# A four-stage transformer block: front rebuilt, norms in groups, batch 0 prepared in the feed-forward

**Profile.** The page is one execution under the profiler, slowest core; times in us unless marked ns, Lnnn a source line. Parts: engine busy times, 40 slices in busy tenths (PEclk is TensorE's granted clock), DMA queues, the critical chain, the costliest instruction groups (busy, mean ns, idle before and its releaser), DMA issues.

```text
span 868.5 us, 12007 instructions
## 1 busy us (share of the span) xinstructions
PE 743.7 (86%) x3761; PEld 584.0 (67%) x3764; DVE 605.3 (70%) x1128; ACT 415.8 (48%) x817; POOL 311.1 (36%) x356
## 2 busy tenths in 40 slices
PE   2704647379999999899998999989999999999997
PEld 2502333367776778667776687767888888888886
DVE  4896962666696676966779688777666666666665
ACT  1203324257665667557675566544434434434332
POOL 3054201655595565945579366630000000000000
PEclk9865868699999999999999999999999999999999
DMA  7413000000000000000000100012433233343321
GB/s 261 156 48 97 2 0 24 1 0 2 0 1 1 13 0 0 0 12 0 0 0 0 37 1 1 6 36 75 140 128 118 94 127 115 97 127 111 100 91 49
DMA packets 25117, 44.90 MB, mean 52 GB/s; under 512 B 2752, under 2 KB 9728, under 8 KB 24832
## 3 DMA queue, kind: packets, MB, share of 16 engines
q1 hardware_dynamic: 23552, 43.98, 15.6%
q10 hardware_dynamic: 1536, 0.56, 0.2%
HBM read 43.35 MB, written 1.18 MB: 51 GB/s over the span
## 4 chain that ended last, share of the span: by engine, by line
PE 66%; DVE 21%; issue 5%; ACT 4%; DMA 2%; SPq 1%; POOL 1%; DVEq 0%; ACTq 0%
PE ps L788 13%; PE ps L790 13%; PE ps L789 13%; PE ps L940 4%; PE ps L942 3%; PE ps L941 3%; PE ps L1002 3%; PE ps L1014 3%; DVE nmx L1410 3%; PE ps L1072 3%; DVE paT_lo L1320 2%; PE ps L1048 2%; DMA w2f<-in_w2T 1%; DVE qf L1487 1%; DVE XN L1202 1%
## 5 line engine op out<-in xcount | busy, mean ns | idle before, releaser
L788 PE MATMUL ps<-lnT_hi,W_hi 128*128 128x512 f32 x272 | 106.0, 390 | 0.0
L790 PE MATMUL ps<-lnT_hi,W_lo 128*128 128x512 f32 x272 | 105.8, 389 | 0.0
L789 PE MATMUL ps<-lnT_lo,W_hi 128*128 128x512 f32 x272 | 105.8, 389 | 0.0
L524 POOL TENSOR_TENSOR pa<-pa,rin 128x384 f32<-128x384 f32 (+1 forms) x64 | 62.6, 978 | 119.3 <-DVE rin L1428 119.2
L732 ACT ACTIVATE aT_hi<-aT 128x512 fp32r<-128x512 f32 x68 | 43.0, 632 | 109.3 <-DVE aT L1353 109.3
L619 ACT ACTIVATE paT_hi<-ps 128x512 fp32r<-128x512 f32 x112 | 62.8, 597 | 67.7 <-PE ps L1072 67.5
L625 ACT ACTIVATE pa<-ps,nbq,qsc 128x384 f32<-128x384 f32 (+1 forms) x128 | 91.9, 730 | 5.3 <-DVE nbq L1417 5.3
L1320 DVE TENSOR_TENSOR paT_lo<-ps,paT_hi 128x512 fp32r<-128x512 f32 x112 | 73.3, 679 | 17.1 <-ACT paT_hi L619 17.0
L1320 DVE TENSOR_TENSOR aT_lo<-aT,aT_hi 128x512 fp32r<-128x512 f32 x68 | 47.1, 693 | 47.2 <-ACT aT_hi L732 47.2
L1596 DVE TENSOR_TENSOR hT<-hT,cb 128x512 f32<-128x512 f32 x64 | 44.2, 691 | 41.1 <-ACT hT L726 38.2
L1410 DVE TENSOR_REDUCE nmx<-ps 128x2 f32<-128x768 f32 (+1 forms) x64 | 69.2, 1082 | 1.9 <-PE ps L1063 1.9
(11 more groups left out here) (239 smaller groups left out, 1864.3 us busy)
## 6 DMA issues: line engine op xcount, KB each, us to landing
cb<-c_rows SPq DMA_DIRECT2D x64, 256.0 KB, 3.5
kst<-in_experts SPq DMA_DIRECT2D x34, 384.0 KB, 3.0
stag<-in_wq SPq DMA_DIRECT2D x2, 1024.0 KB, 8.4
stag<-in_wo SPq DMA_DIRECT2D x2, 1024.0 KB, 5.5
X<-in_x SPq DMA_DIRECT2D x4, 256.0 KB, 4.8
ctxT<-in_ctxT_in SPq DMA_DIRECT2D x1, 1024.0 KB, 12.5
ctx_sb<-in_ctx_in SPq DMA_DIRECT2D x1, 1024.0 KB, 15.4
ctB<-in_ctxT_in SPq DMA_DIRECT2D x4, 256.0 KB, 2.5
```

Of the source, the lines that this page charges most:

```text
L524: nc.gpsimd.tensor_tensor(pa[:, s, i, 0:n], pa[:, s, i, 0:n], rin[:, s, i:i + 1].to_broadcast([P, n]), ALU.mult).then_inc(pn_done, 1)
L788: mm(out, lhs[0], rhs[0], start=start, stop=False)
L789: mm(out, lhs[0], rhs[1], start=False, stop=False)
L790: return mm(out, lhs[1], rhs[0], start=False, stop=stop)
```

**Timings so far.**

| what | value |
|---|---|
| median of 3 runs (lowest, highest) | 872.11 us (869.91, 873.2) |
| the profiled execution: its own time, its span | 870.35 us, 868.5 us |
| mean granted TensorE clock | 0.947 |
| busy over the span: PE, DVE, ACT, POOL | 86%, 70%, 48%, 36% |
| PE busy in 40 to 60, 60 to 80, 80 to 100 us | 5.11, 5.39, 12.97 us of 20 |
| PE busy in 120 to 140, 160 to 180, 200 to 220 us | 10.74, 10.60, 19.75 us of 20 |
| POOL busy in 40 to 60, 60 to 80, 80 to 100 us | 8.60, 12.11, 7.18 us of 20 |

**Task.**

```
x: (4, 256, 256) f32;  ctx: (4, 256, 256);  mask: (4, 256)
x += tanh(g_xattn[0]) * attn0(layernorm(x), ctx, mask)     # one head of 256, softmax over 256 keys
x += tanh(g_ffn[0])   * ffn0(layernorm(x), w1, w2, w3)     # rows rounded to 255 levels, weights to -1, 0, 1
x += tanh(g_xattn[1]) * attn1(layernorm(x), ctx, ...)      # 16 query heads, 4 key heads of 128, keys: 256 ctx + 256 own, causal
x += tanh(g_ffn[1])   * moe(layernorm(x), ...)             # 32 experts, 6 of them per row, and 2 shared ones

def ffn0(x, w1, w2, w3):            # q(): round rows by 127 / max|row|; t(): round weights by 1 / mean|w|, clip to -1..1
    h = silu(q(x) @ t(w1).T) * (q(x) @ t(w3).T)            # 256 -> 704
    return q(h) @ t(w2).T                                  # 704 -> 256
def attn1(x, ctx, ...):
    q, k, v = x @ wq, x @ wk, x @ wv;  kc, vc = ctx @ wk_ctx, ctx @ wv_ctx
    q, k, kc = rms_norm(q), rms_norm(k), rms_norm(kc);  q, k = rope(q), rope(k)
    ...                                                    # softmax(q [kc k]^T) [vc v], then @ wo
```

**Modification.** The first and second norm go in groups of rows, so that the variance powers of one group run beside the rows of another. The scores of the first attention come ahead of the sums of the feed-forward's weights, and those weights are loaded ahead of ctx. ScalarE rounds the weights, VectorE clips them. wq and wo are loaded whole, once; ScalarE makes the high parts in eight chunks, GpSimd the low parts. VectorE rounds all rows for the up-projections and the hidden rows; GpSimd takes the rounding constant off the hidden rows. The keys and values of batch 0 from ctx are made while the rows are quantised, its own rows are normed and turned during the feed-forward, and its own keys and values come with the last two tiles. The other batches' norms come during the preparation of the attention. In the steady loop the keys' rotation and norm go by halves, the rotation first.

```diff
 sync:
-            for n in range(4):
-                if n:
-                    sp.wait_ge(stag_split, n)
...
-                sp.dma_start(dst, src).then_inc(stag_loaded, 16)
+            sp.dma_start(wq_raw[:, :, :], wq.rearrange("(k p) n -> p k n", p=P)).then_inc(s_wq, 16)
+            sp.dma_start(wo_raw[:, :, :], wo.rearrange("(h p) n -> p h n", p=P)).then_inc(s_wo, 16)
 gpsimd:
+            for t in range(T):
+                whole_hidden(t)          # hq = hid - MAGIC, 704 elements
+                if t == 3:
+                    norm_power(0, 2, 5)
+                if t < 4:
+                    split_chunk(t)       # low part of 1024 elements of wq or wo
+                elif t == 4:
...
+                else:
+                    split_chunk(t - 2)
 scalar:
+            for i, w in enumerate((w1f, w3f, w2f)):
+                nc.scalar.activation(w[:, :, :], w[:, :, :], ACT.Identity, bias=magic[:, 0:1], scale=wscale[:, i:i + 1]).then_inc(w_round, 1)
+            high_chunk(0)
...
-                nc.scalar.activation(sil[:, s, 0:BANK], ps[:, 3 * s, :], ACT.Silu, scale=dq1[:, t:t + 1])
-                nc.scalar.activation(sil[:, s, BANK:HID], ps[:, 3 * s + 2, 0:HT], ACT.Silu, scale=dq1[:, t:t + 1]).then_inc(sil_done, 1)
+                nc.scalar.activation(sil[:, s, :], psf[:, at:at + HID], ACT.Silu, scale=dq1[:, t:t + 1]).then_inc(sil_done, 1)
 tensor:
+            first_key(0, ctxT[:, 0], 1, 0)
+            first_key(1, ctxT[:, 0], 1, 1)
+            first_key(0, ctxT[:, 0], 3, 2)
+            first_key(1, ctxT[:, 0], 3, 3)
...
-            for t in range(T):
-                turn_hidden(t)
+            for t in range(T + 1):
                 if t + 2 < T:
                     up(t + 2)
-                down(t)
-            pe.wait_ge(x2_done, T)
-            transposes(2 * T, XN)
+                if t:
+                    if t == 6:
+                        pe.wait_ge(hqT_moved, 5)
+                        turn_rows(2 * T, 0, 6)
+                    turn_hidden(t - 1)
+                    if t == 7:
+                        pe.wait_ge(hid_done, 7)
+                        first_key(2, lnB, 0, 0)
+                        first_key(3, lnB, 0, 1)
+                    if t == 8:
+                        first_key(2, lnB, 2, 2)
+                        pe.wait_ge(hid_done, 8)
+                        first_key(3, lnB, 2, 3)
+                    down(t - 1)
 vector:
+            v.wait_ge(rstd_ready, 3)
+            normalise_rows(0, 4)
+            scales(0, 4)
+            v.wait_ge(rstd_ready, 4)
+            normalise_rows(4, 8)
+            scales(4, 8)
+            trio = ((w1f, w1q), (w3f, w3q), (w2f, w2q))
+            for i, (w, q) in enumerate(trio):
+                v.wait_ge(w_round, i + 1)
+                nc.vector.tensor_scalar(q[:, :, :], w[:, :, :], MAGIC, -1.0, ALU.subtract, ALU.max).then_inc(w_clip, 1)
...
+            v.wait_ge(qs_ready, 2)
             for t in range(T):
-                last = nc.vector.tensor_scalar(big[:, t, :], XN[:, t, :], qs[:, t:t + 1], MAGIC, ALU.mult, ALU.add)
-            chain(last)
-            for t in range(T):
-                nc.vector.tensor_scalar(xq[:, t, :], big[:, t, :], MAGIC, None, ALU.subtract).then_inc(xq_done, 1)
+                nc.vector.tensor_scalar(XN[:, t, :], XN[:, t, :], qs[:, t:t + 1], MAGIC, ALU.mult, ALU.add).then_inc(x_round, 1)
+            whole_rows(0, 4)
+            value_low(0, 2)
+            whole_rows(4, 8)
+            value_low(1, 3)
+            for i, (w, q) in enumerate(trio):
+                v.wait_ge(w_clip, i + 1)
+                last = nc.vector.tensor_scalar(q[:, :, :], q[:, :, :], 1.0, None, ALU.min)
+            last.then_inc(wq_ready, 1)
```

More of the change, by code:

```diff
@@ L73, in build @@
         place(0)
+        wq_at = nc.sbuf_base
         wq_p = pair("wq", [P, KD, NH * DH])
         place(192)
+        wo_at = nc.sbuf_base
         wo_p = pair("wo", [P, NH, D])
+        wq_raw = over("wq_raw", [P, KD, NH * DH], wq_at + 16384)
+        wo_raw = over("wo_raw", [P, NH, D], wo_at + 16384)
         place(0)
@@ L199, in build, with row, over_next @@
             pen = kt2_flat[:, 3 * T * (E + 2):3 * T * (E + 2) + T * NGRP].rearrange("p (t g) -> p t g", t=T)
+        def row(at):
+            spot = [at]
+            def over_next(name, shape, dt=F32, size=4):
+                a = over(name, shape, spot[0], dt)
+                n = size
+                for d in shape[1:]:
+                    n *= d
+                spot[0] += -(-n // 32) * 32
+                return a
+            return over_next
+        ctxT = over("ctxT", [P, B, KD, M], bat_at)
+        ctx_sb = over("ctx_sb", [P, B, 2, D], kst_at)
+        lay = row(kst_at + 8192)
+        w1f, w3f = [lay(name, [P, KD, HID]) for name in ("w1f", "w3f")]
+        XN = lay("XN", [P, T, D])
+        lay = row(v_at)
+        pT = lay("pT", [P, 2, T * P])
+        madd = lay("madd", [P, B * M])
+        cs = lay("cs", [P, 2, 2, DH])
+        ones = lay("ones", [P, P])
+        gate_sb = lay("gate_sb", [P, KD, E])
+        mrow = lay("mrow", [P, B * M], U8, 1)
+        big = over("big", [P, T, D], q_at)
+        w2f = over("w2f", [P, HC, D], qt_at)
+        lay = row(pa_at)
+        w1q, w3q = [lay(name, [P, KD, HID], BF16, 2) for name in ("w1q", "w3q")]
+        w2q = lay("w2q", [P, HC, D], BF16, 2)
+        xqT = lay("xqT", [P, KD, T * P], BF16, 2)
+        hq = lay("hq", [P, 2, HID], BF16, 2)
+        hqT = lay("hqT", [P, 2, HC, P], BF16, 2)
+        sil = lay("sil", [P, 2, HID])
+        xq = over("xq", [P, T, D], pa_at + 2 * 2816 + 3072 + 4096 + 2816 + 3072, BF16)
+        hid = lay("hid", [P, 2, HID])
+        wsum, wmean, wnorm, wscale = [lay(name, [P, 3]) for name in ("wsum", "wmean", "wnorm", "wscale")]
+        tgw = lay("tgw", [P, 1])
+        magic = lay("magic", [P, 1])
+        valid = lay("valid", [P, B])
+        mx, nb, sm, co, amax, qs, dq1, dq3, ha, hs, hc = [
+            lay(name, [P, T]) for name in ("mx", "nb", "sm", "co", "amax", "qs", "dq1", "dq3", "ha", "hs", "hc")]
         ps = es.enter_context(nc.psum_tensor("ps", [P, 8, 512], F32))
+        psf = ps[:, :, :].rearrange("p a n -> p (a n)")
         s_x = [sem(f"x_loaded{b}") for b in range(B)]
         s_ctx = sem("ctx_loaded")
+        s_ctxT = sem("ctxT_loaded")
+        s_wq = sem("wq_loaded")
+        s_gate = sem("gate_weights_loaded")
+        s_wo = sem("wo_loaded")
         s_msk = sem("mask_loaded")
@@ L321, in build, with chunk @@
         block = es.enter_context(nc.Block())
+        def chunk(parts, c):
+            if c < 4:
+                return [w[:, :, c * 512:(c + 1) * 512] for w in parts[0]]
+            return [w[:, 4 * (c - 4):4 * (c - 3), :] for w in parts[1]]
+        SIDES = (((0, 512, 0), (512, HID, 512)), ((0, 320, 704), (320, HID, 1024)))
         UB = 2 * NG
@@ L456, in _ @@
             last.then_inc(consts_made, 1)
[L458 to L471, removed]
@@ L472, in _, with whole_hidden @@
-            ln_power(2)
+            pool.wait_ge(s_gate, 16)
+            chain(nc.gpsimd.tensor_scalar(gate_p[0][:, :, :], gate_sb[:, :, :], 1.0, 1.0, ALU.mult, ALU.mult))
+            nc.gpsimd.tensor_tensor(gate_p[1][:, :, :], gate_sb[:, :, :], gate_p[0][:, :, :].bitcast(F32), ALU.subtract).then_inc(gate_split, 1)
+            norm_power(0, 4, 3)
+            norm_power(4, 8, 4)
+            def whole_hidden(t):
+                s = t % 2
+                pool.wait_ge(hid_round, t + 1)
+                if t >= 2:
+                    pool.wait_ge(hqT_done, t - 1)
+                nc.gpsimd.tensor_scalar(hq[:, s, :], hid[:, s, :], MAGIC, 1.0, ALU.subtract, ALU.mult).then_inc(hq_done, 1)
@@ L494, in attention @@
                         nc.gpsimd.tensor_tensor(q2[:, :, h:DH], q[:, :, 0:h], bc(SW[:, 0, t, h:DH], REP, h), ALU.mult).then_inc(qt_done, 1)
-                    if j == UB - 3 and new:
+                    if j == UB - 3 and not old:
+                        pool.wait_ge(k_ssq, 4)
+                        key_scales(2, 4).then_inc(krs_ready, 1)
+                    if j == UB - 3 and new and old:
                         bn = b + 1
@@ L547, in split_expert @@
                 nc.gpsimd.tensor_tensor(parts[1][:, 0, :], W[:, e, :], parts[0][:, 0, :].bitcast(F32), ALU.subtract).then_inc(w_split, 1)
+            for t in range(T):
[5 more added lines that the diff above has]
+                elif t == 4:
+                    pool.wait_ge(k_ssq, 2)
+                    chain(key_scales(0, 2))
+                    k4 = kst[:, 0:2, :].rearrange("p c (g d) -> p (c g) d", d=DH)
+                    pool.wait_ge(k_moved, 2)
+                    chain(nc.gpsimd.tensor_tensor(k4, k4, krs[:, 0:2 * NG].unsqueeze(2).to_broadcast([P, 2 * NG, DH]), ALU.mult))
+                elif t == 5:
+                    nc.gpsimd.tensor_tensor(k4, k4, bc(nw[:, 1, :], 2 * NG), ALU.mult).then_inc(kf_ctx, 1)
+                else:
+                    split_chunk(t - 2)
+            for n in (6, 7):
```

(222 more changed lines are left out.)

304 lines of the change are left out of this document (132 added, 172 removed).

**Forecast.** Ahead of the steady loop, one chain crossing the engines was taken to bound the kernel, not any one engine. Gains of 13 and 32 us sum to 45, less 5 for waits: 832 us, between 816 and 850.

**Outcome.** The edit saved 4.9% of the run time.

The changed kernel takes 829.3 us (median of 4 runs, 828.28 to 829.56). The kernel before took 872.22 us beside it. The ratio is 0.9511, with a 95% interval from 0.9493 to 0.9528: 43 us or 4.9% less.

What follows compares the result with a forecast made beforehand.

Steps and rivals of the forecast that it cites:

- two large steps: Start to first up-projection, 13 us earlier; from there to the first row maximum, 32 us less; 45 us in sum.
- Up to the up-projections: Stretch before the feed-forward: first up-projection at 61 us instead of 73.67, 13 earlier.
- 5.0 for the norm: Normalising eight rows before the up-projections: from 8.53 us to some 3.5, as no split runs there.
- 4.6 for the rounding: Rounding eight rows before the up-projections: from 8.06 us to some 3.5, as no split runs there.
- 6 for the weights: Before the up-projections: scores ahead of the weight sums, and weights rounded by ScalarE, give about 6 us more.
- 4 given back: Before the up-projections: rounding by VectorE, clips and value rests take some 4 us back.
- From there to the first maximum: First up-projection to the second attention's first row maximum: 67 us instead of 99.4, 32 less.
- a rounding that each hidden tile loses to GpSimd: Feed-forward: each of eight row tiles hands one rounding from VectorE to GpSimd; no separate size given.
- GpSimd's shorter splits: Feed-forward: the splits should mostly end before VectorE's next rounding; no separate size given.
- the last value tile: Batch 0's key and value tiles move into the feed-forward; the last value tile 47 us behind the first up-projection.
- the first maximum came 24.8 behind that: After batch 0's last value tile: first row maximum put 20 us behind it, 67 in all from the first up-projection.
- The 5 us taken off for waits left out: Whole sum: 5 us taken off the 45 us gain for waits the forecast leaves out, giving 832 us.

**Why the prediction came out as it did.**

The time, 829.3 us, lies within the range and close to the 832 us forecast. Its two large steps were off by 7 and 14 us, in opposite directions, and largely cancelled: that the total came so close is in part luck.

**The main cause.** Of the 43 us, 38 came ahead of the steady loop (the first row maximum of the second attention at 134.80 us and not at 172.95), and three parts of the change account for most of these: the weights off the way to the first addition, GpSimd's splits off VectorE's norm and rounding, and batch 0 under the feed-forward. No single part carries them. Undone alone in the changed kernel, the new treatment of the feed-forward's weights cost 8.5 us (838.24 us). Putting the preparation of batch 0 behind the feed-forward again cost 9.3 us (838.29 us), a part of it because GpSimd's splits then met seven of the eight hidden roundings. Done alone in the kernel before, taking GpSimd's splits away from VectorE gave 11.8 us (860.09 us). Together that is about 30 us at most. That the three parts add up was not tried.

The steady loop was 3.1 us shorter in the traces. No run isolates why. Its keys' rotation and norm now go by halves, and TensorE's waits for the normed keys fell, but other waits moved too. The views of waits of TensorE (engine, line, waited for: us in total, times, longest us) show it, over 300 us of the loop before:

```profile
PE ps L1026 <- DVE kst L1468: 6.1, 3, 2.0
PE ps L1048 <- DVE qf L1487: 5.8, 6, 1.4
PE ps L1072 <- DVE paT_lo L1320: 3.4, 8, 1.0
```

and after:

```profile
PE ps L1184 <- DVE paT_lo L1499: 6.8, 10, 1.0
PE ps L1160 <- DVE qf L1662: 3.7, 6, 0.7
PE ps L1138 <- DVE kst L1638: 2.9, 3, 1.0
```

The waits for normed keys (kst) fell by 3.2 us and those for rotated queries (qf) by 2.1, while those for the low parts of the softmax weights (paT_lo) rose by 3.4.

The remaining 10 us or more were not isolated by a run. A trace points at some of them: with batch 0 prepared behind the feed-forward again, the stretch from the last tile's addition to the first row maximum of the second attention was still 40.0 us and not 51.7.

**Up to the up-projections: 13 us forecast, 20 measured.** The mechanism was right, the sizes were not. The terms that the forecast names give 11.6 us by themselves and not 13: 5.0 for the norm, 4.6 for the rounding, 6 for the weights, less 4 given back. The norm and the rounding were put at 3.5 us each and took 2.75 and 2.19, 2 us better than forecast. The mis-sized term is the weights: moving their sums and roundings was put at 6 us with some 4 given back. Undoing it made the first addition to x 10.6 us later (40.44 for 29.89) and the first up-projection 7.7 later, so 2.8 were given back. The chain of waits of the kernel before shows where the 6 fell short (start us, us, what):

```profile
25.07 4.80 DVE wsum L1214 x3
...
32.87 0.61 ACT pr L580 x2
...
37.66 4.02 PE ps L827 x16
41.70 0.88 DVE X L1250 x2
```

VectorE had waited 4.42 us for the weights, summed them, and only then taken the maxima of the scores; so the softmax (L580) began at 32.87, and TensorE's products (L827) let the first addition start at 41.70. Beside them VectorE made nine passes over the weights, 7.9 us up to 41.1. The addition needs none of the nine, but leaving out only these would hardly have brought it forward, as the products ended so late.

**From there to the first maximum: 32 us forecast, 18 measured.** This is the step that failed. It counted a rounding that each hidden tile loses to GpSimd as a gain, and had GpSimd's shorter splits mostly end before VectorE's next rounding. VectorE's pass was 0.53 us; on GpSimd it took 2.57 us, so the splits started late and held later roundings: 2.66, 2.64 and 1.42 us for an operation of 0.59. TensorE waited for the last passes too, ahead of the own keys of batch 0. With the pass back on VectorE the stretch was 77.3 us instead of 81.2; with an addition of the negative constant in place of the subtraction, in a single run, 75.3. So the pass explains some 6 of the 14 us that were missing. In the changed kernel the last value tile ended 56.4 us behind the first up-projection, where 47 were forecast, and the first maximum came 24.8 behind that, where 20 were. With the short pass these were 49.3 and 26.0 us. So 6 of the other 8 us lie behind the last value tile: there VectorE still rotates and scales the keys and norms six more tiles of rows before TensorE can transpose them. The last 2 lie in the tiles.

**The collisions.** The forecast rested on VectorE's operation waiting until GpSimd's split ended. That held in both directions of the test: without splits the norm fell from 8.53 to 2.68 us, and where the change put a split in front of a rounding, the rounding ended 0.4 us behind the split (66.52 for 66.14). The Trainium skill's page "SBUF — State Buffer", section "SBUF: two separate sides", says that GpSimd shares a pair of ports with those VectorE operations that run in a two-port mode or read two SBUF operands, under an exclusive lock held for the whole instruction, so that whichever comes second blocks fully. The splits agree with it. GpSimd's slow pass with the subtraction does not: in the changed kernel, inside the pass from 84.64 to 87.21 us, VectorE normed two tiles of rows in 0.77 us, close to the pace of its norm beside no such pass (four tiles in 1.37), and there the measurement decides.

```profile
84.64 2.57 POOL L490 TENSOR_SCALAR hq<-hid 128x704 bf16<-128x704 f32 x1 [0.47 <-DVE hid L1440]
85.11 0.77 DVE L1312 TENSOR_SCALAR XN<-X,mv,rstd 128x256 f32<-128x256 f32 x2
```

**The rest of the sum.** The 5 us taken off for waits left out were too few for the second stretch; the first stretch made up for it. The 3 us of the steady loop were not forecast.

**What to carry to other kernels.**

Before work is handed to an idle engine, price the very operation there and ask what it pushes back in that engine's queue: half a microsecond taken off VectorE came back as 2.6 on GpSimd, and the loss appeared in VectorE's next operation. Work that the next result doesn't need (here the sums and the rounding of weights ahead of the scores' maxima and the additions) should stand behind that result in the engine's order. And a long two-input GpSimd instruction is best placed under VectorE operations that it doesn't block; here a hidden row's maximum and products with a PSUM operand kept their 0.89 us beside it, while roundings and norms of whole tiles from SBUF to SBUF waited for its end.

**What the runs showed of the hardware that was not expected.**

GpSimd's tensor_scalar over 128x704, f32 to bf16, took 2.56 us with a subtraction of a constant followed by a multiplication by 1, and 0.78 us with an addition of the negative constant or with two multiplications (one run each): 3.6 ns an element against 1.1. The Trainium skill's page "GPSIMD Engine Reference", section 4.1 "Engine selection", calls operations with one input roughly line-rate on GpSimd. The addition and the multiplications come near that here, with 0.78 us where VectorE took 0.53 for the same pass; the subtraction does not, and the measurement decides.
